# K's parts stored once and as they are made, paired heads side by side, biases added by VectorE

### What is the reference?

```python
x = x + causal_attention(layernorm(x))      # Q,K,V with bias, relative bias, 16 heads of 8
x = x + recurrent_ffn(layernorm(x))
x = x + mamba(layernorm(x))
x = x + recurrent_ffn(layernorm(x))
x = x + latent_attention(layernorm(x))      # K and V from a latent of 32, biases, not causal
x = x + expert_ffn(layernorm(x))            # top 2 of 8 experts
x = x + rotary_attention(layernorm(x))      # no bias, causal, rotated Q and K
x = x + expert_ffn(layernorm(x))

# each attention:
q, k, v = x @ Wq + bq, x @ Wk + bk, x @ Wv + bv     # 16 heads of 8 columns
scores = q @ k.T / sqrt(8)
out = softmax(scores) @ v @ Wo + bo
# rotary: q = q * cos + rotate_half(q) * sin, over the pairs (2c, 2c+1) of each head
```

### Which lines change?

`project` stores V as soon as it is ready, and then each part when both of its sides are made: for Q a part is written to all the places that use it, for K each part is written once. The stack of K in DRAM has three parts instead of six places, and the places are the outer dimension in front of the 128 rows. `attend` loads Q with one transfer for each row of pairs and K with three (parts 0 to 2 into places 0 to 2, parts 0 and 1 into places 3 and 4, part 0 into place 5). The columns of the weights, the biases, cos and sin are laid out so that the two pairs of heads that a group holds side by side are neighbours in DRAM. VectorE adds the bias of Q and K in place of ScalarE, for batch n + 1 at the end of its step n.

```diff
-Q_PARTS = (0, 0, 0, 1, 1, 2)
-K_PARTS = (0, 1, 2, 0, 1, 0)
+PARTS = 3
 STEPS = ((0, 3), (3, 2), (5, 1))
-PLACES = len(Q_PARTS)
+PLACES = sum(count for _, count in STEPS)
...
-            def whole_of(n):
-                for s, bias in enumerate(("bq", "bk")):
-                    act.wait_ge(side_mm, 2 * n + s + 1)
-                    if n >= 2:
-                        act.wait_ge(rest_ready, 2 * (n - 2) + s + 1)
-                    act.activation(whole[:, s, n % 2], side_ps[:, s, 0], ACT.Identity, bias=w[bias]
-                                   ).then_inc(side_read, 1)
...
-                if not rotary:
-                    whole_of(n)
...
+            def whole_of(n):
+                for s, bias in enumerate(("bq", "bk")):
+                    dve.wait_ge(side_mm, 2 * n + s + 1)
+                    if n >= 2:
+                        dve.wait_ge(rest_ready, 2 * (n - 2) + s + 1)
+                        dve.wait_ge(high_ready, 2 * (n - 2) + s + 1)
+                    dve.tensor_scalar(whole[:, s, n % 2], side_ps[:, s, 0], w[bias], None, ALU.add
+                                      ).then_inc(side_read, 1)
...
             scaled(1)
+            if not rotary:
+                whole_of(0)
...
+                if not rotary and n + 1 < NB:
+                    whole_of(n + 1)
...
-            def store(n, u):
-                for first, count in STEPS:
-                    for s in range(2):
-                        dst = stacks[s][n, :, first:first + count]
-                        src = (parts[:, Q_PARTS[first], 0, u].unsqueeze(1).to_broadcast([P, count, T]) if s == 0
-                               else parts[:, 0:count, 1, u])
-                        sp.dma_start(dst, src).then_inc(stored[u], 16)
+            def store_v(n, u):
                 sp.dma_start(v_dram[n].rearrange("p c g d -> p (c g d)"), v_sb[:, u].rearrange("p c d -> p (c d)")
                              ).then_inc(stored[u], 16)
 
+            def store_part(n, u, part):
+                first, count = STEPS[part]
+                sp.dma_start(stacks[0][n, first:first + count].rearrange("i p t -> p i t"),
+                             parts[:, part, 0, u].unsqueeze(1).to_broadcast([P, count, T])).then_inc(stored[u], 16)
+                sp.dma_start(stacks[1][n, part], parts[:, part, 1, u]).then_inc(stored[u], 16)
+
             for n in range(NB):
                 sp.wait_ge(v_ready, n + 1)
+                store_v(n, n % PB)
+                sp.wait_ge(high_ready, 2 * n + 2)
+                store_part(n, n % PB, 0)
                 sp.wait_ge(middle_ready, 2 * n + 2)
+                store_part(n, n % PB, 1)
                 sp.wait_ge(low_ready, 2 * n + 2)
-                store(n, n % PB)
+                store_part(n, n % PB, 2)
...
-            def heads_of(src, bb, g, r):
-                return src[ds(bb, 1), 4 * DK * g:4 * DK * (g + 1)
-                           ].rearrange("a (q r d) i t -> r (a d i) q t", q=2, r=2)[r]
+            def heads_of(s, count, bb, g, r):
+                at = 4 * DK * g + 2 * DK * r
+                return stacks[s][ds(bb, 1), 0:count, at:at + 2 * DK].rearrange("a i (d q) t -> (a i) d (q t)", q=2)
+
+            def load_heads(q, k, bb, g, loaded):
+                for r in range(2):
+                    sp.dma_start(q[HALF * r:HALF * r + ROWS, g % 2].rearrange("p q t -> p (q t)"),
+                                 heads_of(0, PLACES, bb, g, r)).then_inc(loaded, 16)
+                for r in range(2):
+                    for first, count in STEPS:
+                        at = HALF * r + DK * first
+                        sp.dma_start(k[at:at + DK * count, g % 2].rearrange("p q t -> p (q t)"),
+                                     heads_of(1, count, bb, g, r)).then_inc(loaded, 16)
 
             def load_s(b, k):
                 bb, g = spread(b, k)
-                for dst, src in ((s_q, stacks[0]), (s_k, stacks[1])):
-                    for r in range(2):
-                        sp.dma_start(dst[HALF * r:HALF * r + ROWS, g % 2], heads_of(src, bb, g, r)
-                                     ).then_inc(s_loaded[g % 2], 16)
+                load_heads(s_q, s_k, bb, g, s_loaded[g % 2])
 
             def load_t(no, b, k):
                 bb, g = spread(b, k)
-                for dst, src in ((t_q, stacks[0]), (t_k, stacks[1])):
-                    for r in range(2):
-                        sp.dma_start(dst[HALF * r:HALF * r + ROWS, g % 2], heads_of(src, bb, g, r)
-                                     ).then_inc(t_loaded[g % 2], 16)
+                load_heads(t_q, t_k, bb, g, t_loaded[g % 2])
...
-        stacks = [nc.dram_tensor(f"stack_{s}", [NB, P, PLACES, T], BF16).ap() for s in "qk"]
+        stacks = [nc.dram_tensor(f"stack_{s}", [NB, count, P, T], BF16).ap()
+                  for s, count in (("q", PLACES), ("k", PARTS))]
...
+    side = np.arange(P).reshape(4, 2, 2, DK).transpose(0, 2, 3, 1).reshape(P)
     lies = np.arange(P).reshape(2, 2, 4, DK).transpose(0, 2, 1, 3).reshape(P)
...
-    o["rot_w"] = c(np.stack([f["L1_attn_b_" + n] for n in ("Wq", "Wk", "Wv")] + [f["L1_attn_b_Wo"][lies]], 1))
+    o["latent_kv"] = c(np.stack([f["L1_attn_a_Wk"][:, side], f["L1_attn_a_Wv"]], 1))
+    o["rot_w"] = c(np.stack([f["L1_attn_b_" + n][:, side] for n in ("Wq", "Wk")] + [f["L1_attn_b_Wv"],
+                                                                           f["L1_attn_b_Wo"][lies]], 1))
```

More of the change, by code:

```diff
@@ L1086, in attend @@
     GROUPS = 4 * NB
+    S_LOADS = 16 * 2 * (1 + len(STEPS))
+    T_LOADS = S_LOADS + 16 * 2
     HALF = P // 2
@@ L1247, in _ @@
             for u in range(2):
-                sp.wait_ge(s_loaded[u], 64 * (GROUPS // 2))
-                sp.wait_ge(t_loaded[u], 96 * (GROUPS // 2))
+                sp.wait_ge(s_loaded[u], S_LOADS * (GROUPS // 2))
+                sp.wait_ge(t_loaded[u], T_LOADS * (GROUPS // 2))
                 sp.wait_ge(v_loaded[u], 16 * (GROUPS // 2))
@@ L1337, in scores_s @@
                 if pair == 0 and i == 0 and r == 0:
-                    pe.wait_ge(s_loaded[g % 2], 64 * (2 * bb + g // 2) + 64)
+                    pe.wait_ge(s_loaded[g % 2], S_LOADS * (2 * bb + g // 2) + S_LOADS)
                 pe.wait_ge(s_read, USES_OF_GROUP * (4 * bb + g) + 2 * NTILE * pair + 2 * i + r + 1)
@@ L1364, in scores_t @@
                 if pair == 0 and i == 0 and 0 in heads:
-                    pe.wait_ge(t_loaded[g % 2], 96 * (2 * b + g // 2) + 96)
+                    pe.wait_ge(t_loaded[g % 2], T_LOADS * (2 * b + g // 2) + T_LOADS)
                 banks = [bank(v, g, pair, i, r) for r in range(2)]
@@ L2631, in _ @@
                 dst, src = turn
[L2632 to L2635, removed]
+                for k in range(2):
+                    d = dst[:, k].rearrange("p (c two q) -> p c two q", two=2, q=2)
+                    s = src[:, k].rearrange("p (c two q) -> p c two q", two=2, q=2)
+                    dve.tensor_scalar(d[:, :, 0], s[:, :, 1], -1.0, None, ALU.mult).then_inc(made, 1)
+                    dve.tensor_copy(d[:, :, 1], s[:, :, 0]).then_inc(made, 1)
 def lay_out(inputs):
@@ L2665, in lay_out @@
     bf16 = mybir.dt.np(BF16)
+    side = np.arange(P).reshape(4, 2, 2, DK).transpose(0, 2, 3, 1).reshape(P)
     lies = np.arange(P).reshape(2, 2, 4, DK).transpose(0, 2, 1, 3).reshape(P)
-    o["l0_w"] = c(np.stack([f["L0_attn_a_" + n].T for n in ("WQ", "WK", "WV")] + [f["L0_attn_a_WO"].T[lies]], 1))
-    o["l0_b"] = c(np.stack([f["L0_attn_a_" + n] for n in ("bQ", "bK", "bO")], 1))
+    o["l0_w"] = c(np.stack([f["L0_attn_a_" + n].T[:, side] for n in ("WQ", "WK")] + [f["L0_attn_a_WV"].T,
+                                                                              f["L0_attn_a_WO"].T[lies]], 1))
+    o["l0_b"] = c(np.stack([f["L0_attn_a_bQ"][side], f["L0_attn_a_bK"][side], f["L0_attn_a_bO"]], 1))
     o["l0_bv"] = c(np.broadcast_to(np.tile(f["L0_attn_a_bV"], 4), (P, 4 * P)))
-    o["mla_w"] = c(np.stack([f["L1_attn_a_Wq"], f["L1_attn_a_Wo"][lies]], 1))
-    o["mla_b"] = c(np.stack([f["L1_attn_a_" + n] for n in ("bq", "bk", "bo")], 1))
+    o["mla_w"] = c(np.stack([f["L1_attn_a_Wq"][:, side], f["L1_attn_a_Wo"][lies]], 1))
+    o["mla_b"] = c(np.stack([f["L1_attn_a_bq"][side], f["L1_attn_a_bk"][side], f["L1_attn_a_bo"]], 1))
     o["mla_bv"] = c(np.broadcast_to(np.tile(f["L1_attn_a_bv"], 4), (P, 4 * P)))
@@ L2674, in lay_out @@
     o["latent_b"] = c(f["L1_attn_a_bl"][:, None])
-    o["latent_kv"] = c(np.stack([f["L1_attn_a_" + n] for n in ("Wk", "Wv")], 1))
-    o["rot_w"] = c(np.stack([f["L1_attn_b_" + n] for n in ("Wq", "Wk", "Wv")] + [f["L1_attn_b_Wo"][lies]], 1))
+    o["latent_kv"] = c(np.stack([f["L1_attn_a_Wk"][:, side], f["L1_attn_a_Wv"]], 1))
+    o["rot_w"] = c(np.stack([f["L1_attn_b_" + n][:, side] for n in ("Wq", "Wk")] + [f["L1_attn_b_Wv"],
+                                                                           f["L1_attn_b_Wo"][lies]], 1))
     i = np.arange(P)
@@ L2688, in lay_out @@
```

(2 more changed lines are left out.)

### What did one profiled run look like?

One profiled execution on the slowest core, in us unless ns is written; L12 is line 12 of the kernel. 1 busy time (PEld: TensorE's weight loads), 2 busy tenths in 40 slices (PEclk: granted clock), 3 DMA queues, 4 the chain that ended last, 5 costly groups with the idle time before them and its releaser, 6 DMA issues. The chain is left out here.

```text
span 4601.7 us, 90789 instructions
## 1 busy us (share of the span) xinstructions
PE 3890.0 (85%) x29059; PEld 1964.6 (43%) x29060; DVE 3232.7 (70%) x7580; ACT 2955.6 (64%) x6013; POOL 2373.0 (52%) x2953
## 2 busy tenths in 40 slices
PE   7489899899677777779879999996988699897897
PEld 4144444463222222225423333335974244443796
DVE  3388888547799999994459999982126688886113
ACT  7388888767666666666758888883324366675332
POOL 3166666310599898980321444444545235565452
PEclk9699999999899999999979999998989799999998
DMA  7633333103300100000263333324665534442666
GB/s 248 181 85 86 86 87 87 37 0 137 132 30 29 41 31 29 29 15 0 98 201 87 90 90 91 91 75 150 212 203 186 158 103 109 109 112 75 202 213 198
DMA packets 500317, 485.91 MB, mean 106 GB/s; under 512 B 160194, under 2 KB 434755, under 8 KB 499808
## 3 DMA queue, kind: packets, MB, share of 16 engines
q1 hardware_dynamic: 481744, 443.29, 32.4%
q0 software_dynamic: 18160, 37.42, 2.3%
HBM read 321.07 MB, written 159.42 MB: 104 GB/s over the span
## 5 line engine op out<-in xcount | busy, mean ns | idle before, releaser
L1623 ACT ACTIVATE p_probs<-p_t_ps 128x512 f32<-128x512 f32 (+1 forms) x2048 | 1030.3, 558 | 365.7 <-PE p_t_ps L1394 176.4
L1413 PE MATMUL p_o_ps<-p_probs,p_v_st 128*32 128x256 f32 (+3 forms) x8704 | 724.2, 406 | 1.4 <-ACT p_probs L1608 1.0
L1719 DVE TENSOR_REDUCE p_row_max<-p_s_ps 128x1 f32<-128x512 f32 x1024 | 632.8, 678 | 56.1 <-PE p_s_ps L1343 56.0
L2420 POOL TENSOR_TENSOR p_dbx<-p_dtx,p_b_sb 128x512 f32<-128x512 f32 x512 | 635.5, 1272 | 42.7 <-DVE p_state L2469 40.0
L1343 PE MATMUL p_s_ps<-p_s_k,p_s_q 48*128 48x512 bf16 (+3 forms) x3072 | 614.8, 336 | 46.0 <-DVE p_row_max L1716 25.5
L1376 PE MATMUL p_t_ps<-p_t_q,p_t_k 50*128 50x512 bf16 (+3 forms) x3072 | 548.0, 335 | 111.5 <-ACT p_probs L1623 46.9
L2469 DVE TENSOR_TENSOR_SCAN p_state<-p_da,p_dbx 128x1024 f32<-128x1024 f32 x256 | 584.2, 2282 | 20.9 <-issue 18.0
L1716 DVE CUSTOM_DVE_ANT_0 p_tried<-p_s_ps,p_s_bias 128x512 bf16<-128x512 f32 (+3 forms) x1024 | 440.5, 481 | 128.4 <-PE p_s_ps L1343 126.2
L1716 DVE CUSTOM_DVE_ANT_0 p_tried<-p_s_ps,c_mask_row 128x512 bf16<-128x512 f32 (+3 forms) x1024 | 442.9, 486 | 104.6 <-PE p_s_ps L1343 98.9
L1279 POOL TENSOR_TENSOR p_probs<-p_probs,xn 128x384 f32<-128x384 f32 (+1 forms) x384 | 409.0, 1094 | 161.4 <-ACT p_probs L1621 161.2
L2242 PE MATMUL p_y_ps<-p_prod,c_ident 128*128 128x512 f32 x1024 | 484.4, 595 | 3.4 <-DVE p_gated L2486 3.4
(11 more groups left out here) (308 smaller groups left out, 7197.7 us busy)
## 6 DMA issues: line engine op xcount, KB each, us to landing
p_wb<-in_w SPq DMA_DIRECT2D x142, 512.0 KB, 3.5
p_s_q<-stack_q SPq DMA_DIRECT2D x384, 96.0 KB, 2.3
p_s_k<-stack_k SPq DMA_DIRECT2D x384, 96.0 KB, 2.4
p_t_q<-stack_q SPq DMA_DIRECT2D x384, 96.0 KB
p_t_k<-stack_k SPq DMA_DIRECT2D x384, 96.0 KB
mamba_inputs<-p_out SPq DMA_DIRECT2D x16, 1536.0 KB, 5.6
p_raw<-routed_rows SPq DMA_DIRECT2D x142, 130.0 KB, 3.2
stack_q<-p_parts SPq DMA_DIRECT2D x48, 384.0 KB, 2.6
```

Source lines behind the costliest of these rows:

```text
L1413: mm = pe.matmul(o_ps[32 * j:32 * j + 32, at:to], v_st[:, g % 2, c, j, :], probs[:, g % 2, j, place[c] + at - first:place[c] + to - first] ...
L1623: act.activation(exps, tile, ACT.Exp, scale=scale).then_inc(expd, 1)
L1719: read = dve.tensor_reduce(found, scores, X, ALU.max)
L2420: pool.tensor_tensor(dbx[:, n % R, half(h)], dtx[:, u, h], b_sb[:, n % RB], ALU.mult).then_inc(dbx_ready, 1)
```

### How long did it take before?

| quantity | before |
|---|---|
| time, median of 3 runs | 4606.88 us (4604.72 to 4607.03) |
| profiled execution, its own time | 4603.5 us |
| its span | 4601.7 us |
| TensorE busy | 3890.0 us (85%) |
| VectorE busy | 3232.7 us (70%) |
| ScalarE busy | 2955.6 us (64%) |
| GpSimd busy | 2373.0 us (52%) |
| DMA moved | 485.91 MB in 500317 packets, mean 106 GB/s |

### Did it help?

Change in run time: +19.2%.

| | before | after |
|---|---|---|
| time, median | 4606.95 us (4600.21 to 4609.45, 8 runs) | 5489.89 us (5479.28 to 5496.21, 8 runs) |
| ratio to before | | 1.1918, 95% interval 1.1905 to 1.1931 |
| span of the profiled execution | 4601.7 us | 5482.7 us |
| TensorE / VectorE / ScalarE / GpSimd busy, us | 3890.0 / 3232.7 / 2955.6 / 2373.0 | 4256.4 / 3312.9 / 2931.1 / 2368.8 |
| DMA packets, MB | 500317, 485.91 | 398184, 467.08 |

The account below looks back on a forecast made before the run. The prediction took DMA to bound the first projection and ScalarE the second, with slack on SyncE in the attentions; 14.5 + 15.5 + 1 - 4 = 27 us less gave 4580 us, range 4562 to 4599.

Parts of the forecast that it names:

- The sign: Whole kernel: predicted faster, at 4580 us; chances faster 0.88, same 0.06, slower 0.06.
- the price of an issue: Attention groups, SyncE: eight more DMAs at 0.25 to 0.3 us, the other eight 0.4 instead of 0.45; 4 us charged.
- strongest rival: 192 attention groups: SyncE's queue becomes the limit, 0.3 us more each, 58 us added, 4634 us; slower given 0.06.
- one such gap: Third attention: SyncE's margin before storing the shifts, 1.3 us; some groups get their shifts up to 0.7 us late.
- The first projection: First projection: DMA-bound, then ScalarE the limit ahead of VectorE; 13 us less over 15 batches, 1 or 2 more.
- The second projection: Second projection: ScalarE the limit, two of its ten operations leave; 15 us less over 15 batches.
- The third projection: Third projection, with rotation: no bias step and not bound by its stores; given 1 us.

### Why was the prediction wrong?

**The sign.** The forecast was 4580 us, faster, and the kernel took 5489.89 us. The main cause is the time that SyncE needs to issue the loads of Q and K in the attentions. Sixteen loads of the new pattern take 10.7 us of a group's 15.05 us, where eight of the old one took 3.5 us of 10.8; SyncE hardly stands free any more (it waits 0.3 us a group for other engines in the first attention, 4.0 before), the shifts are stored, brought back and loaded late, and TensorE waits 583.1 us for them (25.9 before). With only the addresses changed, so that each of the sixteen loads reads rows that lie one behind the other in DRAM, the kernel took 4640.8 us: 849 of the 883 us are gone. With only eight such loads it took 4571.0 us. Both kernels load other rows than the scores want, so they measure the cause and are no repair. They also let the shifts land sooner, which the paragraph on the landing of the shifts takes apart.

**The step that failed: the price of an issue.** The prediction held that four issues of Q and four of K in a group would cost 0.4 instead of 0.45 us and that eight more would cost 0.25 to 0.3 us each: 2 us more a group, of which most would vanish in slack, 4 us in all. The 0.25 to 0.3 us were an estimate with no row of such a load behind it. Measured were 0.75 us for Q and 0.73, 0.65 and 0.43 us for K's three, 7.2 us more a group. The price of an issue did not follow the number of pieces (96 of 1 KB took 0.43 us, 48 of 2 KB 0.75) nor the bytes. It followed the pattern: the SBUF side is one run of 48, 24 or 16 partitions, the DRAM side places of 8 rows each with a jump between them. With the rows one behind the other in DRAM, the same pieces cost 0.42 us for Q and 0.3 to 0.4 us for K. The number of issues alone is not the cause: with each of K's loads of the old pattern cut in three, sixteen issues a group as well, the kernel took 4849.3 us.

**The landing of the shifts.** The prediction took no account of what the loads do to the transfer behind them. SyncE waits for the landing of the shifts before it loads them, so a late landing lengthens its period too. In the first attention the store of the shifts landed 1.3 us (median) after its issue in the kernel before and 2.8 us in the changed one. With the two levels of the DRAM side exchanged, so that each load begins with 8 rows instead of 6, 3, 2 or 1 places, it was 1.5 us, and the kernel took 5213.2 us, 277 us less. So the late landing is the smaller part of the loss; 606 us were left with an issue of Q at 0.66 us and six of K at 3.8 us as before the exchange. The Trainium skill, page "DMA: Bandwidth & Descriptors", section "Why a DMA increments its semaphore by 16 and not by 1", says that a transfer is spread over the largest number of DMA engines, up to 16, that divides the slowest dimension of both sides, and that the issuing sequencer itself adds the rest of the semaphore's 16. By that rule 48 rows against 6 places run on 6 engines and 24 against 3 on 3. The landing times agree with it: 1.3 us behind loads for which the rule gives 16 engines, 1.5 us behind 8, and 3.5 us behind 6, in the kernel with eight loads of the new pattern. The packets agree to the last one, if each engine that takes part adds one small packet. For the sixteen loads of a group the rule gives 76 engines in all in the changed kernel, 128 with the levels exchanged and 208 with the rows one behind the other. Over 192 groups that is 9984 and 25344 more than in the changed kernel, and the profiles have 160194 and 175554 packets under 512 B against its 150210. The rule does not explain the long issues by itself, as K's loads of 24 and 16 rows against a leading 8 still took 0.65 to 0.67 us.

**The rival was named with the wrong size.** The prediction's strongest rival said that SyncE's queue becomes the limit of all 192 groups, at 0.3 us more in each, for 4634 us. The mechanism is the one that came; the size was 4.55, 3.9 and 5.7 us more in each group of the three attentions, 891 us. When a queue becomes the limit, all of its excess counts at once: with sixteen issues in the old pattern the kernel took 4849.3 us, with eight of the new one 4776.6 us, but with sixteen of the new one 5489.9 us. The slack of SyncE, a few us a group, absorbs one increase in part and not both. Before, SyncE waited 4.0, 5.1 and 2.4 us a group for other engines in the three attentions, and the third, with the least room, lost the most. The prediction looked at one such gap, 1.3 us of one group.

**The first projection: right in sum, not in its new limit.** It was seen as bound by its DMA (share 1.00 at 343 GB/s) and was to give 13 us and 1 or 2 more. The attention behind it starts its first store of the shifts 12.8 us earlier. ScalarE was to be the limit afterwards, ahead of VectorE; in the stretch from 60 to 110 us after, VectorE is busy for 49.78 of 50 us and ScalarE for 45.88. With VectorE's bias alone, nothing else changed, the kernel took 4603.2 us against 4601.6: moving ScalarE's work gave nothing by itself while the stores filled the DMA engines. Nor did the early stores add to it without fewer bytes: in the kernel that had both but stored all six places of K (and loaded K whole), the first store of the shifts started at 208.5 us, against 207.1 before and 194.3 in the changed kernel. So it is K's fewer bytes that made the gain possible; they were not tried without the other two.

**The second projection: wrong limit.** ScalarE was called the limit, busy for 67.54 of 80 us, and 15 us were expected. The same stretch had TensorE busy for 73.28 us. In the stretch in which the batches run steadily TensorE is busy for 87.00 of 87.00 us before and after, the products of Q and K span 86.1 us in both, and the expected 15 us did not come. With VectorE's bias alone ScalarE was busy for 69.67 instead of 83.29 of 87 us, and the products still spanned 86.1 us. The third projection stays at 108.8 us for its products in both; 1 us was forecast.

### What carries over to other kernels?

Before loads are cut or rearranged in a stage whose transfers one queue issues, add up that queue's issues and the landings that it waits for in one period, and compare the sum with the period; what is over it is paid in full. Take the price of an issue from a trace of a load with the same pattern and the same load ahead of it, not from its bytes or its number of pieces. The cheap loads here were those whose DRAM rows lay one behind the other, or whose two sides both fell into rows of twice 1 KB, so lay out the DRAM side at the store for the load that is issued often. To find the limit of a stage, read a stretch that lies wholly inside it, and compare all engines in it.

### What was not expected of the hardware?

- The issue of 96 KB took 0.43 us as 48 rows of twice 1 KB, 0.42 us as 48 rows of 2 KB in one block, 0.66 us as 8 times 6 rows of 2 KB, and 0.75 us as 6 times 8. The Trainium skill, page "DMA: Bandwidth & Descriptors", section "Anatomy of one DMA — SWDGE (gpsimd) path", calls the time of generating descriptors small and variable, with many to be had before their cost shows. That is told of GpSimd's path; on SyncE's queue here half as many pieces took longer (0.75 against 0.43 us), so their number does not set the price. Whether it is the number of levels on the DRAM side or the two sides falling apart differently was not separated.
- An issue of the cheap patterns depends on what stands ahead of it. In the kernel before, the first load of Q in a group took 0.31 us (median) where SyncE had stood free for over 0.5 us, 0.43 us right behind another load of Q or K, and 0.62 us right behind the load of the values. With the sixteen loads that read rows one behind the other, K's load of 24 rows took 0.39 us behind one of 48 rows and 0.30 us behind one of 8. With eight loads of the new pattern Q's took 0.72 us even where SyncE had stood free, so there the price is the load's own.
- The one-place loads of K (8 rows of 2 KB) took 0.43 to 0.47 us in the kernels with two-level loads around them and 0.3 us with the rows one behind the other. That may be their pattern or what stands ahead of them in the queue; no run tells these two apart.
- TensorE's granted clock fell with its waits: 0.83 in the stretch from 500 to 600 us after (a mean over its two levels, 1.2 and 2.4 GHz), where it was busy for 75.75 of 100 us, against 1.00 in the same stretch before, at 89.69 us. With the sixteen loads of rows one behind the other it was 1.00 again, at 90.45 us, so the clock was a consequence of the waits.
- With eight loads of rows one behind the other the third attention took 576.1 us from its first to its last store of the shifts instead of 584.2, and the first attention's first store of the shifts came 19.0 us earlier than before, against 12.8 us in the changed kernel. That is about 14 us beyond the projections' gain. Single profiles differ here by some us (with VectorE's bias alone the third attention took 580.6 us), so only the 31 us of the whole kernel are sure, and what gave the part above 13 us was not tried.
